# The state scans of a mamba layer: B applied to the transposed dt*x, C's rows read back from DRAM

**Profile.** One profiled execution on the slowest core, in us unless ns is written; L12 is line 12 of the kernel. 1 busy time (PEld: TensorE's weight loads), 2 busy tenths in 40 slices (PEclk: granted clock), 3 DMA queues, 4 the chain that ended last, 5 costly groups with the idle time before them and its releaser, 6 DMA issues.

```text
span 1451.8 us, 16322 instructions
## 1 busy us (share of the span) xinstructions
PE 1221.3 (84%) x5704; PEld 746.4 (51%) x5704; DVE 1001.1 (69%) x1944; ACT 596.5 (41%) x995; POOL 242.7 (17%) x211
## 2 busy tenths in 40 slices
PE   5997888999997565769999977889989966757798
PEld 3675444676664222236667644446766622312565
DVE  6666665555685996977764776655556779789665
ACT  4543455344225345422234424554432254455222
POOL 3001000000200461532000010000001015436110
PEclk9999799999998697889999999999999978969899
DMA  6203120001010000010200122100010100000120
GB/s 209 58 23 103 46 61 3 1 1 44 15 59 0 1 0 0 0 59 1 66 23 1 39 64 75 32 2 0 1 59 1 58 0 0 0 0 1 58 62 12
DMA packets 27314, 45.06 MB, mean 31 GB/s; under 512 B 3648, under 2 KB 19296, under 8 KB 27040
## 3 DMA queue, kind: packets, MB, share of 16 engines
q1 hardware_dynamic: 27232, 44.02, 10.1%
HBM read 36.34 MB, written 8.19 MB: 31 GB/s over the span
## 4 chain that ended last, share of the span: by engine, by line
PE 61%; DVE 21%; issue 8%; ACT 4%; DMA 2%; POOL 1%; SPq 1%; DVEq 0%; POOLq 0%; ACTq 0%
PE bank L1403 12%; PE bank L1405 11%; PE bank L1404 11%; PE bank L1569 8%; DVE n_h L1371 4%; DVE a_mx L1307 3%; PE bank L1412 3%; PE bank L1481 3%; DVE bank L1363 3%; PE bank L1542 2%; PE bank L1628 2%; PE bank L1728 2%; DMA a_k<-stack_dram 2%; PE bank L1603 2%; PE bank L1666 1%
## 5 line engine op out<-in xcount | busy, mean ns | idle before, releaser
L1156 DVE SCALAR_TENSOR_TENSOR f_hl<-bank,f_hh 128x512 fp32r<-128x512 f32 x192 | 131.8, 689 | 129.0 <-ACT f_hh L831 128.1
L831 ACT ACTIVATE f_hh<-bank 128x512 fp32r<-128x512 f32 x192 | 114.7, 597 | 189.0 <-PE bank L1481 188.6
L765 POOL TENSOR_TENSOR n_hc<-n_h,n_cs 128x512 f32<-128x512 f32 x128 | 160.8, 1272 | 140.8 <-DVE n_h L1371 86.8
L893 ACT ACTIVATE m_sl<-bank 128x512 f32<-128x512 f32 x144 | 85.8, 597 | 220.6 <-PE bank L1405 218.5
L1403 PE MATMUL bank<-xT_h,mw_h 128*128 128x512 f32 x288 | 161.0, 559 | 7.0 <-DVEq L506 4.3
L1728 PE MATMUL bank<-n_hc,ident 128*128 128x512 f32 x256 | 151.0, 712 | 10.8 <-POOL n_hc L765 9.8
L1371 DVE TENSOR_TENSOR_SCAN n_h<-n_da,bank 128x512 f32<-128x512 f32 x128 | 149.1, 1201 | 3.6 <-POOL n_hc L765 3.6
L984 ACT ACTIVATE n_da<-n_dt,amat 128x512 f32<-128x512 f32 x128 | 91.7, 721 | 132.1 <-DVE n_h L1371 125.1
L1569 PE MATMUL bank<-m_h,mw 128*128 128x512 f32 x288 | 145.6, 594 | 0.0
L1307 DVE TENSOR_REDUCE a_mx<-bank 128x1 f32<-128x384 f32 (+3 forms) x176 | 106.2, 637 | 50.2 <-PE bank L1668 47.6
L1223 DVE TENSOR_TENSOR m_t<-m_sl,bank 128x512 f32<-128x512 f32 x128 | 87.9, 686 | 73.7 <-PE bank L1405 72.6
(11 more groups left out here) (231 smaller groups left out, 2397.2 us busy)
## 6 DMA issues: line engine op xcount, KB each, us to landing
m_c<-comb_dram SPq DMA_DIRECT2D x28, 512.0 KB, 5.1
a_q<-stack_dram SPq DMA_DIRECT2D x8, 512.0 KB, 4.7
a_k<-stack_dram SPq DMA_DIRECT2D x16, 256.0 KB, 5.2
stage_fw<-in_fw_dram SPq DMA_DIRECT2D x6, 512.0 KB, 7.6
stack_dram<-R SPq DMA_DIRECT2D x16, 192.0 KB, 2.8
w_stage<-in_mw_dram SPq DMA_DIRECT2D x9, 256.0 KB, 2.7
stack_dram<-R SPq DMA_DIRECT2D x16, 128.0 KB, 2.6
m_c0b<-comb_dram SPq DMA_DIRECT2D x4, 512.0 KB, 3.6
```

Source lines behind the costliest of these rows:

```text
L765: n_hcs.by(nc.gpsimd.tensor_tensor(n_hc[:, m, :], n_h[:, m, :], n_cs[:, n // 2 % 2, :], ALU.mult))
L831: f_hi.by(act.activation(f_h[0][:, i % 4, :], bank[:, i % 3, :], ACT.Relu))
L1156: f_lo.by(V.scalar_tensor_tensor(f_h[1][:, i % 4, :], bank[:, i % 3, :], 0.0, f_h[0][:, i % 4, :].bitcast(F32), ALU.max, ALU.subtract))
```

**Timings so far.**

| | us |
|---|---|
| median of 3 runs | 1458.77 (1455.15 to 1463.09) |
| the profiled execution | 1453.59, its span 1451.8 |
| TensorE busy | 1221.3 (84%) |
| VectorE busy | 1001.1 (69%) |
| ScalarE busy | 596.5 (41%) |
| GpSimd busy | 242.7 (17%) |
| products with C on GpSimd (n_hc) | 128 of 1.272 |
| copies of C's row on ScalarE (n_cs), in a window with two of the mamba units | 32 of 0.576 |
| mean granted TensorE clock | 0.937 |

**Task.**

```python
hidden = _rmsnorm(residual, norm_w)
x, z = jnp.split(hidden @ W_in, 2, axis=-1)        # 256 inner channels each
x = silu(causal_conv4(x) + conv_b)
x_dbl = x @ W_x                                     # 64 + 16 + 16 columns
dt = softplus(x_dbl[..., :64] @ W_dt + b_dt)
Bm, Cm = x_dbl[..., 64:80], x_dbl[..., 80:96]
A = -jnp.exp(A_log)                                 # 256 x 16
def step(h, inp):                                   # over the 512 tokens
    x_t, dt_t, B_t, C_t = inp
    dA = jnp.exp(dt_t[..., None] * A)
    h = dA * h + (dt_t * x_t)[..., None] * B_t[:, None, :]
    return h, jnp.einsum('bdn,bn->bd', h, C_t)
...
out = ((ys + x * D) * silu(z)) @ W_out
return residual + out
```

**Patch.** B's columns come from TensorE transposed (tokens on the partitions), so that a state's B is one number per partition. dt*x is transposed once per unit and copied to SBUF (`n_tx`); ScalarE scales it by B (four copies of 128x256 per state) and TensorE turns the result back (eight transposes per state) into one of four PSUM banks, which the scan reads. C's rows are written to DRAM and read back spread over all partitions, two states per load, eight loads per unit, in a ring of three. `n_da`, `n_h` and `n_hc` have four buffers instead of two. The first load of the expert unit behind the second mamba unit of a pair waits for that unit's last product with C.

```diff
-        def drive(m):
-            return bank[:, (1, 6)[m], :]
+        def drive(i):
+            return bank[:, (0, 1, 6, 4)[i % 4], :]
+        def dtx_rows(c):
+            return bank[:, 4 + c // 2, c % 2 * NHALF * P:(c % 2 + 1) * NHALF * P]
...
+            def state_rows(k):                      # SyncE
+                sp.wait_ge(n_crs.sem, n_crs.at(k, 0))
+                n_cwr.by(sp.dma_start(c_dram, n_crow[80:96]))
+                sp.wait_ge(n_cwr.sem, n_cwr.at(k, 0))
+                for j in range(C_LOADS):
+                    if j >= C_RING:
+                        sp.wait_ge(n_hcs.sem, n_hcs.at(k, 4 * (j - C_RING) + 3))
+                    n_cld[j % C_RING].by(sp.dma_start(n_cs[:, j % C_RING],
+                                                      c_dram[2 * j:2 * j + 2].unsqueeze(0).to_broadcast([P, 2, T])))
...
-                    for n in range(2 * NSTATE):     # GpSimd
-                        m = n % 2
-                        pool.wait_ge(n_scan.sem, n_scan.at(k, n))
-                        pool.wait_ge(n_csc.sem, n_csc.at(k, n // 2))
-                        if n >= 2:
-                            pool.wait_ge(n_ya.sem, n_ya.at(k, n - 2))
-                        n_hcs.by(nc.gpsimd.tensor_tensor(n_hc[:, m, :], n_h[:, m, :], n_cs[:, n // 2 % 2, :],
-                                                         ALU.mult))
+                    for i in range(2 * NSTATE):
+                        pool.wait_ge(n_scan.sem, n_scan.at(k, i))
+                        j = i // 4
+                        if i % 4 == 0:
+                            pool.wait_ge(n_cld[j % C_RING].sem, n_cld[j % C_RING].at(k, j // C_RING))
+                        if i >= 4:
+                            pool.wait_ge(n_ya.sem, n_ya.at(k, i - 4))
+                        n_hcs.by(nc.gpsimd.tensor_tensor(n_hc[:, i % 4, :], n_h[:, i % 4, :],
+                                                         n_cs[:, j % C_RING, i // 2 % 2, :], ALU.mult))
...
-                act.wait_ge(n_dts.sem, n_dts.at(k, 0))        # ScalarE
+                for i in range(2):
+                    act.wait_ge(n_dts.sem, n_dts.at(k, i))
+                    decays(k, i)
+                act.wait_ge(n_dxt.sem, n_dxt.at(k, 0))
+                n_txa.by(act.activation(flat(n_tx[:, 0:2]), bank[:, 4, :], ACT.Copy))
+                act.wait_ge(n_txa.sem, n_txa.at(k, 0))
+                act.wait_ge(n_txd.sem, n_txd.at(k, 0))
+                inputs(k, 0)
                 for n in range(NSTATE):
-                    for m in range(NHALF):
-                        if n >= 1:
-                            act.wait_ge(n_scan.sem, n_scan.at(k, 2 * n + m - 2))
-                        n_das.by(act.activation(n_da[:, m, :], n_dt[:, m, :], ACT.Exp, scale=amat[:, m, n:n + 1]))
-                    act.wait_ge(n_cr.sem, n_cr.at(k, n))
-                    if n >= 2:
-                        act.wait_ge(n_hcs.sem, n_hcs.at(k, 2 * n - 3))
-                    n_csc.by(act.activation(n_cs[:, n % 2, :], bank[:, 0, :], ACT.Copy))
-                    hand_over(u, n)
+                    if n + 1 < NSTATE:
+                        inputs(k, n + 1)
+                        decays(k, 2 * n + 2)
+                        decays(k, 2 * n + 3)
+                    hand_over(u, n - 1)
+            def decays(k, i):
+                if i >= 4:
+                    act.wait_ge(n_scan.sem, n_scan.at(k, i - 4))
+                n_das.by(act.activation(n_da[:, i % 4, :], n_dt[:, i % 2, :], ACT.Exp,
+                                        scale=amat[:, i % 2, i // 2:i // 2 + 1]))
+            def inputs(k, n):
+                if n >= 2:
+                    act.wait_ge(n_dbs.sem, n_dbs.at(k, 2 * n - 3))
+                for c in range(NT):
+                    ins = act.activation(n_sx[:, n % 2, c, :], n_tx[:, c, :], ACT.Copy, scale=n_bT[:, c, n:n + 1])
+                n_sxs.by(ins)
...
-                for n in range(NSTATE):             # VectorE
-                    dve.wait_ge(n_br.sem, n_br.at(k, n))
-                    for m in range(NHALF):
-                        i = 2 * n + m
-                        if n >= 1:
-                            dve.wait_ge(n_scan.sem, n_scan.at(k, i - 2))
-                        n_dbs.by(V.tensor_tensor(drive(m), n_dtx[:, m, :], bank[:, 4 + n % 2, :], ALU.mult))
-                    for m in range(NHALF):
-                        i = 2 * n + m
-                        dve.wait_ge(n_dbs.sem, n_dbs.at(k, i))
-                        dve.wait_ge(n_das.sem, n_das.at(k, i))
-                        if n >= 1:
-                            dve.wait_ge(n_hcs.sem, n_hcs.at(k, i - 2))
-                        n_scan.by(V.tensor_tensor_scan(n_h[:, m, :], n_da[:, m, :], drive(m), 0.0,
-                                                       ALU.mult, ALU.add))
-                    hand_over(u, n)
+                for i in range(2 * NSTATE):
+                    dve.wait_ge(n_dbs.sem, n_dbs.at(k, i))
+                    dve.wait_ge(n_das.sem, n_das.at(k, i))
+                    if i >= 4:
+                        dve.wait_ge(n_hcs.sem, n_hcs.at(k, i - 4))
+                    n_scan.by(V.tensor_tensor_scan(n_h[:, i % 4, :], n_da[:, i % 4, :], drive(i), 0.0,
+                                                   ALU.mult, ALU.add))
+                    if i % 2 == 1:
+                        hand_over(u, i // 2)
...
                 n_xdb.by(ins)                       # TensorE
+                for c in range(NT):
+                    for m in range(2):
+                        ins = mm(bank[:, 5, c * NSTATE:(c + 1) * NSTATE], n_xc[:, m, c * P:(c + 1) * P],
+                                 wx[:, m, 64:64 + NSTATE], start=m == 0, stop=m == 1)
+                n_btp.by(ins)
...
+                for m in range(NHALF):
+                    pe.wait_ge(n_dtxs.sem, n_dtxs.at(k, m))
+                    ins = rows(lambda t: dtx_rows(t)[:, m * P:(m + 1) * P],
+                               lambda t: n_dtx[:, m, t * P:(t + 1) * P], ident[:])
+                n_dxt.by(ins)
...
-                for n in range(NSTATE + 2):
+                for i in range(2 * NSTATE + 4):
+                    n, m = divmod(i, NHALF)
                     if n < NSTATE:
-                        if n >= 2:
-                            pe.wait_ge(n_dbs.sem, n_dbs.at(k, 2 * n - 3))
-                        n_br.by(mm(bank[:, 4 + n % 2, :], pick[:, n:n + 1].to_broadcast([96, P]), n_bc[:],
-                                   start=True, stop=True))
-                        if n >= 1:
-                            pe.wait_ge(n_csc.sem, n_csc.at(k, n - 1))
-                        n_cr.by(mm(bank[:, 0, :], pick[:, 16 + n:17 + n].to_broadcast([96, P]), n_bc[:],
-                                   start=True, stop=True))
-                    if n >= 2:
-                        for m in range(2):
-                            pe.wait_ge(n_hcs.sem, n_hcs.at(k, 2 * n - 4 + m))
-                            n_ya.by(mm(bank[:, 2 + m, :], ident[:], n_hc[:, m, :], start=n == 2, stop=n == NSTATE + 1))
-                    hand_over(u, n)
+                        pe.wait_ge(n_sxs.sem, n_sxs.at(k, n))
+                        if i >= 4:
+                            pe.wait_ge(n_scan.sem, n_scan.at(k, i - 4))
+                        n_dbs.by(rows(lambda t: drive(i)[:, t * P:(t + 1) * P],
+                                      lambda t: n_sx[:, n % 2, t, m * P:(m + 1) * P], ident[:]))
+                    if i >= 4:
+                        pe.wait_ge(n_hcs.sem, n_hcs.at(k, i - 4))
+                        n_ya.by(mm(bank[:, 2 + m, :], ident[:], n_hc[:, i % 4, :], start=n == 2, stop=n == NSTATE + 1))
+                    if m == 1:
+                        hand_over(u, n - 1)
```

More of the change, by code:

```diff
@@ L26 @@
 NSTATE, NHALF = 16, 2
+C_RING, C_LOADS = 3, 8
 EPS = 1e-5
@@ L206, in program @@
         tree = sb("tree", [96, TREES, P], BF16)
-        pick = sb("pick", [96, 32], BF16)
         X = sb("X", [P, BATCHES, NT, P])
@@ L319, in program @@
         n_sz = sb("n_sz", [P, NHALF, T], F32, s)
-        n_dtr = sb("n_dtr", [64, T], F32, s)
         n_dt = sb("n_dt", [P, NHALF, T], F32, s)
[L322 to L330, removed]
-        s.close()
-        n_cv = n_cor = n_hc
-        n_abs, n_u, n_ln, n_sq, n_pos = n_db, n_h, n_da, n_cs, n_dtx
+        n_da = sb("n_da", [P, 4, T], F32, s)
+        n_h = sb("n_h", [P, 4, T], F32, s)
+        n_hc = sb("n_hc", [P, 4, T], F32, s)
+        n_sx = sb("n_sx", [P, 2, NT, NHALF * P], F32, s)
+        n_cs = sb("n_cs", [P, C_RING, 2, T], F32, s)
+        n_bT = sb("n_bT", [P, NT, NSTATE], F32, s)
+        s.close()
+        n_dtx = n_xp[:, :, 0:T]
+        n_tx = n_xp[:].rearrange("p m t -> p (m t)")[:, 0:NHALF * T].rearrange("p (c d) -> p c d", c=NT)
+        n_cv, n_dtr, n_crow = n_hc[:, 0:2, :], n_hc[0:64, 2, :], n_hc[:, 3, :]
+        n_abs, n_u, n_ln, n_sq, n_db = n_h[:, 0:2], n_h[:, 2:4], n_da[:, 0:2], n_da[:, 2:4], n_da[:, 0:2]
```

(119 more changed lines are left out.)

**After the run.** Faster: a run takes 2.9% less time than it did.

The kernel takes 1416.7 us (median of 4 runs, 1412.71 to 1422.64) where the kernel before takes 1460.07 us (1455.15 to 1463.09 over 4 runs): a ratio of 0.971, with a 95% interval of 0.9665 to 0.9754. That is 43 us less; 30 us less were forecast, and the time lies inside the range of 1398 to 1455 us.

The account below looks back on a forecast made before the run. The pace of the mamba scans was to pass from VectorE to ScalarE, closely followed by TensorE. Per unit, 11 us less in scans and 4 us more before them left 7 to 8, 30 in all: 1430 us, range 1398 to 1455.

Parts of the forecast that it names:

- The forecast's 3.6 us a state before: Mamba scans before the change: VectorE sets the pace, two scans 2.32 us plus two products with B 1.26 us.
- ScalarE at 3.1 us a state: Mamba scans after: ScalarE sets the pace, two decays 1.3 us plus four scaled copies 1.8 us.
- TensorE, forecast at 2.9 us a state: Mamba scans after: adding up y 1.8 us plus eight transposes, about 2.9 us at full clock, closely behind ScalarE.
- 55 us for a unit's scans: Each unit's 16 states make 50 us, plus some 5 us for coupling, fill and low clock: 55 instead of 66.
- The low clock at the start of the scans: Granted clock 0.50 in the scans' first 8 us, counted with coupling and fill in some 5 us a unit.
- the forecast's 5.6: Mamba scans: TensorE would need about 5.6 us a state at a granted clock of 0.5.
- the rival by which it would, at 1490 us: Clock stays 0.5 for half of each scan stretch: 16 states take 70 us, kernel about 1490; slower given 0.09.
- 4 us more to the first scan: Each unit's start: B's small products before dt about 1.5 us, dt*x transposes, copies and scaling about 2.5 us.
- C's rows by DMA cost nothing: Mamba units: the rows of C come by DMA well ahead of their use and cost nothing.

**Why the prediction was right, and what was mis-sized.**

**The main cause is shown.** The kernel takes 43 us less (1460.07 to 1416.7) because VectorE, which was busy 64.6 of the 65.1 us of a unit's scans (the decays, scans and products of 16 states, with pieces of the next unit's preparation between them), lost the products with B: the scans of a unit take 50.3 us (first unit of a pair) and 47.0 us (second) instead of 65.1 and 64.2. With a VectorE product of the old size put back ahead of each scan the kernel took 1487.2 us, 70 us more, at 3.70 us a state; before the change a state took 3.41 us, so this product is dearer than the old one, but it shows that nothing else in the change helps while VectorE has such a product to do. That the pace of a state was VectorE's before, and that taking 1.26 us of it away pays, was forecast and held. The forecast's 3.6 us a state before is the sum of two durations, 2.32 and 1.26 us; the instructions overlap a little, which makes 3.41.

**ScalarE at 3.1 us a state, where the pace would pass to: the place was right, the size too large.** Between VectorE's pieces for the next unit a state takes 2.84 us and ScalarE is busy 8.00 of 8 us. The forecast put 0.45 us on each of the four scaled copies; four in a row last 1.71 us and one alone 0.50 us, so each further copy costs 0.40 us, and two decays and four copies together take 2.84 us. The Trainium skill, ScalarE: Activation LUTs, section What ACT_TABLE_LOAD costs, gives an instruction with one per-partition operand about 280 ns and 0.833 ns an element, and an overlap of about 93 ns back to back; an estimate from that page is 0.49 us for 256 elements alone and 2.8 us for the six of a state. The trace agrees, with 0.50 us and 2.84 us. TensorE, forecast at 2.9 us a state, needs 2.60 us: that was the pace with two of the four scaled copies left out, TensorE then being busy 8.00 of 8 us.

**55 us for a unit's scans, 16 x 3.1 and 5 us for coupling and a low clock: the step that failed, as to why.** It measured 50.3 and 47.0 us. Sixteen states at the measured 2.84 us are 45.4 us, so the pace was 4.2 us too long, and 4.9 and 1.6 us stand where the forecast had 5. That 5 is near one of the two is luck, as it was meant for other things. The step took the slowest engine's pace times 16 and let VectorE's pieces for the next unit vanish behind it. In fact VectorE's own sum, some 37 us of scans and 7 to 10 us of pieces, is 47.5 and 44.3 us, and the stretch is only 2.7 to 2.8 us longer than that. TensorE's busy time in the stretch, 45.1 and 43.8 us, is close to it too, and no run took work off TensorE, or a piece of the next unit off VectorE, so that VectorE's sum ends the stretch rests on these sums and on two runs that changed ScalarE's work alone. Halving the scaled copies brought a state to 2.60 us, but the kernel only to 1408.2 us; adding a copy of 0.57 us brought it to 3.33 us and the kernel to 1431.4 us, 15 us more, where 60 such copies, fully seen, would make 34. ScalarE's work and VectorE's are so close (42.4 and 44.3 us in the shorter stretch) that neither is free. What lets the one hide behind the other are the four buffers of the scans' two inputs, which the forecast did not price: with two of each the pace late in the unit stayed at 2.83 us, yet the kernel took 1439.2 us, 22 us more. So half of the gain would be gone without them. Buffers give less by themselves: the kernel before, with four for the decays, the states and the products with C but still two for the products with B, took 1449.8 us, 10 us less.

**The low clock at the start of the scans** was put into those 5 us, from the old granted clock of 0.50 in the first 8 us (4.98 us of TensorE busy). It cost the scans nothing that shows. In three of the four units the mean is now 0.86 to 0.90 in these 8 us, in the third it is still 0.50, and the scans of the first and the third unit take 50.3 us each. The windows show the way to the first scan, the stretch with and behind VectorE's pieces, and the first 8 us of the third unit's scans (length, busy us of PE, PEld, DVE, ACT and POOL, granted clock, DMA share, GB/s):

```profile
482.00:486.00 4.00, 1.32 (x7) 1.12 (x6) 0.69 (x1) 3.54 (x9) 0.00 (x0) 0.50 0.01 2
494.00:500.00 6.00, 3.73 (x15) 1.55 (x13) 5.69 (x21) 3.73 (x9) 2.03 (x2) 1.00 0.29 87
500.00:505.00 5.00, 3.55 (x11) 2.20 (x12) 4.76 (x5) 3.90 (x8) 4.25 (x4) 0.64 0.15 48
1182.89:1190.89 8.00, 7.29 (x24) 5.02 (x23) 7.93 (x15) 8.00 (x18) 6.48 (x6) 0.50 0.00 0
```

In the first of them dt*x was copied and first scaled, and the eight transposes just before it took 1.94 us, against 0.60 us for four at the full clock. In the third, behind 6 us in which TensorE was busy for 3.73, part of the 5 us is at half clock. A state costs TensorE 5.1 us at half clock (1187.03 to 1189.59 us for one half of it), near the forecast's 5.6, but in the changed kernel that lasted for 8 us and not for half of the scans: the rival by which it would, at 1490 us, was not seen in any run.

**4 us more to the first scan, 1.5 of them the small products for B's columns.** It is 4.8 us (24.3 to 29.1, 23.0 to 27.8 in the fourth unit; the second took 29.6 in this trace, against 27.8 in the kernels with two input buffers or with a copy added). The small products last 1.85 us on TensorE but cost only 0.7 us, as the run with them behind dt's products shows: in the kernel before TensorE idled 0.90 us there, waiting for ScalarE's copy. The other 4.1 us come from dt*x being turned, copied, scaled and turned back, mis-sized at 2.5 us. From the timeline after, those steps in order:

```profile
480.29 1.94 PE L1442 MATMUL bank<-ident,n_xp 128*128 128x128 f32 x8 [10.11 <-DVE n_xp L1392]
482.27 0.60 ACT L1003 ACTIVATE n_xp<-bank 128x512 f32<-128x512 f32 x1 [1.95 <-PE bank L1442]
...
483.05 3.32 ACT L1026 ACTIVATE n_sx<-n_xp,n_bT 128x256 f32<-128x256 f32 x8 [0.19 <-DVE n_xp L1394]
484.88 3.12 PEld L1442 LDWEIGHTS bank<-ident,n_sx 128*128 128x128 f32 x16 [3.05 <-issue]
484.91 3.33 PE L1442 MATMUL bank<-ident,n_sx 128*128 128x128 f32 x16 [2.68 <-ACT n_sx L1026]
486.03 2.33 DVE L1400 TENSOR_TENSOR_SCAN n_h<-n_da,bank 128x512 f32<-128x512 f32 x2 [3.07 <-PE bank L1442]
```

From the last product dt*x to the first scan it is 5.3 us (480.7 to 486.0), where it was 1.2 us before.

**C's rows by DMA cost nothing: right.** HBM reads rise from 36.34 to 53.11 MB and a load lands 3.7 us after its issue, yet of the 148.9 us that GpSimd idles ahead of its products with C, 147.6 are put down to the scans. That C's rows left ScalarE was worth about 15 us, by the run with a copy of that size added; what it was worth that they also left TensorE no run separates.

**Not forecast:** about 2 us more behind the last scan of the first unit of each pair, where the 16 output products take 3.04 us instead of 2.05 us; the mean granted clock is 0.64 from 541 to 546 us, and was 1.00 from 542 to 547 us before. Why it falls there is not settled.

The sum over the four units in the two traces: 64 us less for the scans (14.8 in the first unit of a pair, 17.2 in the second), 21 us more for the way there (4.8 in three units, 6.5 in one) and 4 us more behind the scans, together 39 us less. Forecast for each unit were 11 less, 4 more and 0, about 30 us less in all. So the forecast was inside its range, but too cautious: the scans shrank by half as much again as it had said.

**What to carry to other kernels.**

When work is moved off the engine that sets a loop's pace, price two things apart: the new pace of one step, and each engine's sum over the whole stretch with all that is interleaved; the larger one is the bound, and buffers decide how near the time comes to it. Here the new pace (ScalarE, 2.84 us) and the old engine's sum (VectorE, 44 to 48 us of a stretch) were within a few us, and two buffers instead of four cost 22 us at an unchanged pace. A window late in the loop shows only the pace; the loss sits around the interleaved pieces.

**What the runs showed of the hardware.**

- Two exponentials of 128x512 and four scaled copies of 128x256 take 2.84 us in a row on ScalarE, while alone they last 0.72 and 0.50 us each, 3.44 us in sum: about 0.1 us of each instruction lies under its neighbour.
- Eight transposes and two float32 products with the identity (two passes each) take TensorE 2.60 us at the full clock, with ScalarE no longer in the way (two of the four scaled copies left out). At a granted clock of 0.50 eight transposes alone took 1.94 us.
- The mean granted clock over the first 8 us of the scans was 0.50 in the kernel before, with TensorE busy 5.0 us of them. In the changed kernel it was 0.89, 0.90, 0.50 and 0.86 in the four units, with TensorE busy 6.9 to 7.3 us, and the first and third unit's scans took 50.3 us each all the same.
